# Third part of the split first expert weights: subtraction between the selection's halves, cast behind the next unit's row copies

## The chip, the cores and the metric

The kernel runs on one core of a Trainium2 chip. TensorE (PE) multiplies matrices, VectorE (DVE) and ScalarE (ACT) do the elementwise work, GpSimd (POOL) does a few root extractions and the row scatter and gather, and SyncE (SP) issues most DMAs. The engines run side by side, each in its own program order, and meet only at semaphores. The metric is the device time of one execution in microseconds (us), as the median of several runs.

## What is computed

A small language-model tower of two layers over 8 sequences of 1024 tokens with 64 features: token embeddings, attention of the normalized rows with themselves, a softmax-routed layer of 8 experts, a convolution with a state-space scan, and a layer of 64 experts of which each token takes two. Each step is added to the running rows `h`.

```python
h = _L0_tok_ref(x, ...)                         # tanh(concat(emb1[x // 128], emb2[x % 128]) @ W.T + b)
h = h + _L0_attn_ref(_layernorm(h, axis=-1))    # softmax(n n^T / 8) n
h = h + _L0_ffn_ref(_layernorm(h, axis=-1), ...)   # gelu, 8 experts, the largest gate picks one
h = h + _L1_attn_ref(_layernorm(h, axis=-1), ...)  # silu, 5-tap convolution, silu, scan over time
h = h + _L1_ffn_ref(_layernorm(h, axis=-1), ...)   # 64 experts, top 2
...
def _L1_ffn_ref(x, Wr, br, W1, b1, W2, b2):
    ...
    for e in range(E):
        h = jax.nn.relu(xf @ W1[e] + b1[e])
        y = h @ W2[e] + b2[e]
        out = out + combine[:, e:e + 1] * y
```

The change concerns `W1` of the last layer, 64 matrices of 64 x 128. For precision it is held as a sum of three bfloat16 parts: part 0 is the cast of `W1`, part 1 the cast of what part 0 leaves over, part 2 the cast of what both leave over.

## The kernel before

The work before the last layer goes in units, one per sequence, numbered 0 to 7. They are software-pipelined: in unit q, every engine works at the attention and the 8 experts of sequence q (`front`), at the state-space layer and the router logits of sequence q-1 (`back`), and at embedding and first norm of sequence q+1 (`pre`). Every engine has its own `unit` function, and the order of calls in it is the order of that engine's instructions: nothing reorders them later. In what follows, the **first half** of unit q runs from the start of PE's transposes of the state-space rows of sequence q-1 (`transposes(prev, 2)`, L713) to the transposition of the attention's context (L793). The **second half** runs from the scan (L1223) through the 8 experts to the next unit's L713.

First half, in order: PE transposes the normalized rows (L713), ACT copies them out (L543), PE multiplies them with the state-space input weights (L724), ACT loads the table for SiLU and applies it twice (L594), DVE runs the five-tap convolution over the result (L1214, L1215), ACT loads the table for Exp (L559), takes the last four exponentials of the attention (L559), and PE weighs rows with them (L755). Then ACT copies the sums (L567) and PE transposes them (L793).

Second half, where the change lands: PE multiplies eight tiles with the experts (L824). DVE multiplies each tile by its selection (L1187) and sums it over the experts (L1191), four tiles in `select(q, range(HALF))`, then the router logits of the sequence before (`logits(prev)`, L1245), then four tiles in `select(q, range(HALF, T))`, then `add_experts` (L1204, L1206), and goes on into the next unit with the norm of the state-space layer (L1081 to L1118), on which PE's L713 waits. A counter `d_done` tells PE which product has been taken out of a bank. ACT has the copies of the next unit's transposed rows there (`evacuate(q.after(), 0)`, L543) and then `selection(q)` (L589).

The weights come in four groups of 16 matrices, one group in each of units 0 to 3 (`SPLIT_UNITS`). A group is two tiles of 128 x 1024 (the last rows of `h_all`, and `w_stage`). ACT casts them into `moe_w1` (`weights_cast`, L608, two instructions per part), DVE subtracts the cast from them (`weights_rest`, L1145, two instructions per part, for parts 0 and 1). Part 0 is cast, subtracted, and part 1 cast, in unit q; the subtraction of part 1 and the cast of part 2 stand in the first half of unit q+1: on DVE ahead of the convolution, on ACT between SiLU and the last four exponentials. SP loads the next group into the two tiles when part 2 has been cast (L412, four DMAs).

`keep_warm` (L848) are multiplications on PE whose result is not used.

Of the kernel before, what the change touches and what calls it, by code (L numbers as in the profile page):

```python
# [59 lines left out]
def lm_tower(nc, a, out):  # L60
    ctx = ExitStack()
    with ctx:
# [200 lines left out]
        SPLIT_UNITS = range(EX // STAGE_E // 2)  # L263
# [33 lines left out]
        def parity(g):  # L297
            return g.n % 2

        def turn_bank(k):  # L300

            return k % 2
# [218 lines left out]
        def _(act):  # L521
# [13 lines left out]
            def evacuate(q, stage):  # L535
                s = parity(q)
                for k in range(TURNED[stage]):
                    act.wait_ge(tr_ready[stage], q.count(TURNED[stage], k + 1))
                    if stage == 0:
                        dst, src = (xt, xt_high, xt_low)[k][s][:, :], trp[turn_bank(k)][:, :].bitcast(F16)  # L540
                    else:
                        dst, src = xt[s][:, k * 512:(k + 1) * 512], trp[turn_bank(k)][:, :].bitcast(F16)[:, 0:512]
                    act.activation(dst, src, ACT.Copy).then_inc(xt_ready[stage], 1)  # L543
# [8 lines left out]
            def exponentials(q, batch, earlier=True):  # L552
                for i in range(batch * BATCH, (batch + 1) * BATCH):
                    act.wait_ge(s_ready, q.count(SJ, i + 1))
                    if i == 4 and not earlier:
                        act.wait_ge(wd_ready, CH)
                    if i >= 8 or earlier:
                        act.wait_ge(pv_done, q.count(SJ, i - 7))
                    act.activation(exps[i % 8], wide[i % 4][:, :], ACT.Exp, scale=D ** -0.5,  # L559
                                   accum_out=rowsum[:, i // T, i % T:i % T + 1]).then_inc(exp_done, 1)  # L560
# [30 lines left out]
            def silu1(q):  # L591
                for g in range(2):
                    act.wait_ge(u_ready, q.count(2, g + 1))
                    act.activation(up[:, parity(q), pad + g * 512:pad + (g + 1) * 512], trp[g][:, :], ACT.Silu,  # L594
                                   bias=ssm_col[:, 0:1]).then_inc(silu1_done, 1)
# [6 lines left out]
            def weights_cast(u, part):  # L602
                for b in range(2):
                    if part == 0:
                        act.wait_ge(w1_loaded[b], 32 * (u + 1))
                    else:
                        act.wait_ge(w1_rest, 2 * (PARTS - 1) * u + 2 * (part - 1) + b + 1)
                    act.activation(moe_w1[:, part, (2 * u + b) * STAGE_E:(2 * u + b + 1) * STAGE_E, :].rearrange("p e n -> p (e n)"), moe_w1f[b], ACT.Copy).then_inc(w1_cast, 1)  # L608
# [5 lines left out]
            def unit(q, front=True, back=True, pre=True):  # L614
                prev = q.before()
                if front:
                    for batch in range(3):
                        exponentials(q, batch, earlier=back)
                if back:
                    evacuate(prev, 2)  # L620
                    silu1(prev)
                if prev.n in SPLIT_UNITS:
                    weights_cast(prev.n, 2)
                if front:
                    exponentials(q, 3, earlier=back)
                    context_sums(q, 0)
                    context_sums(q, 1)
                if back:
                    silu2(prev)
                if pre:  # L630
                    tanh(q.after())
                if q.n in SPLIT_UNITS:
                    weights_cast(q.n, 0)
                if front:
                    evacuate(q, 1)
                    gelu(q)
                if back:
                    evacuate(prev, 3)
                    save_rows(prev)
                if front:  # L640
                    gate_exp(q)
                if q.n in SPLIT_UNITS:
                    weights_cast(q.n, 1)
                if pre:
                    evacuate(q.after(), 0)
                if front:
                    selection(q)

# [339 lines left out]
        def _(dve):  # L988
# [83 lines left out]
            def bc(ap, shape):  # L1072
                return ap.to_broadcast(shape)
# [20 lines left out]
            def root_there(n):  # L1094
                dve.wait_ge(root_ready, n)
# [46 lines left out]
            def weights_rest(u, part):  # L1142
                for b in range(2):
                    dve.wait_ge(w1_cast, 2 * PARTS * u + 2 * part + b + 1)
                    dve.tensor_tensor(moe_w1f[b], moe_w1f[b], moe_w1[:, part, (2 * u + b) * STAGE_E:(2 * u + b + 1) * STAGE_E, :].rearrange("p e n -> p (e n)"), ALU.subtract).then_inc(w1_rest, 1)  # L1145
# [35 lines left out]
            def select(q, tiles):  # L1181

                s = parity(q)

                def product(t):
                    dve.wait_ge(d_ready, q.count(T, t + 1))
                    return dve.tensor_tensor(dtmp[s][:, t % 2, :, :], wide[t % 4][:, :].rearrange("p (d e) -> p d e", d=D),  # L1187
                                             bc(selp[s][:, t, :].unsqueeze(1), [P, D, E8]), ALU.mult)

                def total(t):  # L1190
                    return dve.tensor_reduce(acc[:, t, :], dtmp[s][:, t % 2, :, :], AX, ALU.add)  # L1191

                for t in tiles[::2]:
                    lagging(product(t))
                    lagging(product(t + 1))
                    dve.sem_inc(d_done, 1)  # L1196
                    lagging(total(t))
                    dve.sem_inc(d_done, 1)
                    lagging(total(t + 1))
                all_done()  # L1200
# [81 lines left out]
            def unit(q, front=True, back=True, pre=True):  # L1282
                prev, s = q.before(), parity(q)
                pool_roots = q.n in ROOT_UNITS
                if back and q.n < SEQS:
                    dve.wait_ge(tr_ready[0], TURNED[0] * (q.n + 1))
                if back:
                    layernorm(2, prev, (lambda: top_values(prev.before()) if prev.n else None) if pool_roots else None)
                if back and 0 < prev.n != LAST - 1:
                    if not pool_roots:  # L1290
                        top_values(prev.before())
                    top_indices(prev.before())
                if pre:
                    one_hot(q.after())
                if prev.n in SPLIT_UNITS:
                    weights_rest(prev.n, 1)
                if back:
                    convolution(prev)
                if front:
                    context(q)  # L1300
                if pool_roots:
                    layernorm(1, q, lambda: scan(prev))
                elif back:
                    scan(prev)
                if front and not pool_roots:
                    layernorm(1, q)
                if back:
                    add_ssm(prev)
                    router_deviations(prev)
                if pool_roots:  # L1310
                    router_root = root_asked()
                    first_deviations(q.after())
                    first_root = root_asked()
                    root_there(router_root)
                    router_norm(prev)
                    root_there(first_root)
                    first_norm(q.after())
                else:
                    if back:
                        root(stat)  # L1320
                        router_norm(prev)
                    if pre:
                        first_deviations(q.after())
                        root(stat0)
                        first_norm(q.after())
                if q.n in SPLIT_UNITS:
                    weights_rest(q.n, 0)
                if front:
                    gate_maximum(q)
                if front:  # L1330
                    gate_choice(q)
                    select(q, range(HALF))
                if back:
                    logits(prev)
                if front:
                    select(q, range(HALF, T))
                    add_experts(q)
                if back and prev.n in (LAST - 2, LAST):
                    top_values(prev)
                    top_indices(prev)  # L1340
# [125 lines left out]
```

## Time and profile before

| | |
|---|---|
| median of 3 runs | 897.55 us (894.69 to 899.79) |
| the profiled execution | 904.03 us, its span 902.2 us |
| busy in the span | PE 642.5 us (71%), DVE 563.9 (63%), ACT 345.4 (38%), POOL 297.3 (33%) |
| subtractions L1145 | 16 of 1219 to 1226 ns |
| casts L608 | 24 of 1049 ns |

The page is one execution. In its units no engine is busy all the time: PE, DVE and ACT hand the work to each other, and which of them ends a wait changes several times per unit. So the change is read by stretches of a unit, one unit against another: units 5 and 6 have no part of the weights in their first halves, units 1 to 4 have.

The profile gives the granted clock of PE as a share: 1.00 is 2.4 GHz, 0.50 is 1.2 GHz.

### The profile page before, as it was taken

Reading aid. Unit: us, or ns where it says so; the run is one execution under the profiler, and the core shown is the slowest. Engines: PE = TensorE matmul, PEld = TensorE weight load, DVE = VectorE, ACT = ScalarE, POOL = GpSimd, SP = SyncE. Lnnn points to the kernel's source line nnn. Section 1 sums busy time; section 2 is a strip of 40 time slices with the busy share of each in tenths; the row PEclk is TensorE's granted clock in tenths of the full one; section 3 lists DMA queues with packets and bytes.
Section 4 is the critical chain, followed back from the end, with each engine's and each line's share of the span. In section 5 each row is a group of like instructions: output and inputs, shape, how many; then the busy total and the mean of one; then the engine's idle time right before and its main releaser. Section 6 shows DMA issues by size and latency. Waiting matters only on the chain.

```text
span 902.2 us, 14094 instructions
## 1 busy us (share of the span) xinstructions
PE 642.5 (71%) x4094; PEld 385.1 (43%) x4094; DVE 563.9 (63%) x1545; ACT 345.4 (38%) x769; POOL 297.3 (33%) x297
## 2 busy tenths in 40 slices
PE   2759899889899899999946488224699899970000
PEld 1335363453453553644621154122578677750000
DVE  4567689888778878888688787868522212243111
ACT  1543846655555537356313341202244344430000
POOL 1000020010010010200100577700577677757774
PEclk9979999999979999999786699555799989985555
DMA  4980300300300000000000020010245356532121
GB/s 108 386 162 0 70 1 1 70 1 1 71 1 12 12 1 1 1 1 1 1 0 1 18 117 27 23 27 6 66 131 130 116 114 132 133 105 59 41 44 29
DMA packets 80891, 50.17 MB, mean 56 GB/s; under 512 B 54720, under 2 KB 73536, under 8 KB 79680
## 3 DMA queue, kind: packets, MB, share of 16 engines
q1 hardware_dynamic: 70768, 40.84, 17.1%
q0 software_dynamic: 8192, 8.40, 4.0%
q8 instruction: 36, 0.59, 0.3%
q10 hardware_dynamic: 1872, 0.15, 0.2%
q14 instruction: 23, 0.19, 0.1%
HBM read 17.87 MB, written 23.10 MB: 45 GB/s over the span
## 4 chain that ended last, share of the span: by engine, by line
PE 44%; DVE 20%; POOL 14%; issue 8%; ACT 6%; SPq 5%; DMA 2%; DVEq 0%; POOLq 0%; ACTq 0%
PE wide L824 13%; POOL idx_all L514 7%; POOL xs_dram L502 7%; PE wide L724 5%; PE outp L755 5%; PE outp L970 4%; PE outp L813 4%; SPq L412 2%; PE trp L713 2%; PE outp L867 2%; DVE gst L1223 2%; ACT xt L543 2%; PE wide L745 2%; PE wide L747 2%; PE trp L793 2%
## 5 line engine op out<-in xcount | busy, mean ns | idle before, releaser
L502 POOL DMA_INDIRECT xs_dram<-xn_all,x_rows x128 | 128.8, 1006 | 150.3 <-DVEq L1385 111.9
L492 POOL TENSOR_TENSOR stat<-stat,neg_half 128x8 f32<-128x8 f32 x24 | 39.3, 1638 | 371.0 <-DVEq L1091 371.0
L824 PE MATMUL wide<-ffn_wd,ht 128*128 128x512 f32 x256 | 126.7, 636 | 0.9 <-DVEq L1196 0.9
L1431 DVE TENSOR_TENSOR ering<-outp,idx_all 128x64 f32<-128x64 f32 x256 | 40.2, 217 | 126.0 <-PE outp L970 101.9
L681 ACT ACTIVATE ht<-wide,moe_b 128x128 f32<-128x128 f32 x256 | 73.2, 368 | 114.3 <-PE wide L724 108.7
L543 ACT ACTIVATE xt<-trp 128x512 f16<-128x512 f16 (+1 forms) x56 | 34.2, 654 | 161.5 <-PE trp L713 161.5
L724 PE MATMUL wide<-ering,moe_w 128*128 128x128 f16 x768 | 83.2, 232 | 0.2
L970 PE MATMUL outp<-moe_w,ht 128*128 x512 | 71.5, 284 | 9.2 <-DVEq L1421 8.4
L724 PEld LDWEIGHTS wide<-ering,moe_w 128*128 x768 | 66.4, 101 | 20.2 <-issue 2.3
L514 POOL DMA_INDIRECT idx_all<-ys_dram,y_rows x64 | 64.2, 1003 | 26.9 <-issue 19.2
L970 PEld LDWEIGHTS outp<-moe_w,ht 128*128 128x128 f32 x512 | 63.5, 195 | 17.1 <-issue 10.6
L824 PEld LDWEIGHTS wide<-ffn_wd,ht 128*128 128x128 f32 x256 | 47.8, 199 | 47.0 <-issue 42.6
L514 POOL DMA_INDIRECT xn_all<-ys_dram,y_rows x64 | 60.6, 946 | 21.7 <-issue 19.2
L713 PE MATMUL trp<-ident,xs 128*128 128x128 f16 x384 | 31.9, 236 | 50.2 <-DVEq L1120 35.6
L713 PEld LDWEIGHTS trp<-ident,xs 128*128 128x128 f16 x384 | 26.5, 106 | 69.6 <-issue 68.1
L745 PE MATMUL wide<-hots,xt 128*128 128x512 f16 x128 | 51.4, 401 | 5.6 <-DVEq L1378 4.4
L747 PE MATMUL wide<-hots,xt 128*128 128x512 f16 x128 | 50.9, 398 | 0.0
L559 ACT ACTIVATE ering<-wide 128x512 f32<-128x512 f32 x64 | 37.4, 598 | 32.2 <-PE wide L747 32.2
L1443 DVE TENSOR_TENSOR idx_all<-idx_all,gates 128x512 f32<-128x512 f32 x8 | 5.5, 692 | 67.0 <-DMA idx_all<-ys_dram,y_rows 66.9
L1187 DVE TENSOR_TENSOR gst<-wide,selp 128x512 f32<-128x512 f32 x64 | 42.0, 684 | 8.2 <-PE wide L824 6.4
L1215 DVE SCALAR_TENSOR_TENSOR ht<-up,ssm_taps,ht 128x512 f32<-128x512 f32 x64 | 43.0, 743 | 0.0
L848 PE MATMUL wide<-ffn_w,ones 128*128 128x512 bf16 x169 | 42.4, 389 | 0.0
(217 smaller groups left out, 1152.3 us busy)
## 6 DMA issues: line engine op xcount, KB each, us to landing
xs_dram<-xn_all SPq DMA_DIRECT2D x8, 1024.0 KB, 10.8
ys_dram<-ering SPq DMA_DIRECT2D x64, 128.0 KB
idx_all<-idx_dram SPq DMA_DIRECT2D x8, 512.0 KB, 6.3
h_all<-in_L_ffn_W SPq DMA_DIRECT2D x8, 256.0 KB, 4.3
w_stage<-in_L_ffn_W SPq DMA_DIRECT2D x8, 256.0 KB, 5.6
xs_dram<-xn_all,x_rows POOLq DMA_INDIRECT x128
idx_all<-in_L_ffn_b SPq DMA_DIRECT2D x1, 2048.0 KB, 9.1
out<-h_all SPq DMA_DIRECT2D x8, 256.0 KB, 2.6
```

What stands on the lines that cost most here:

```text
L502: pool.indirect_dma_start(out=xs_dram[half][:, :], out_offset=bass.IndirectOffsetOnAxis(ap=x_rows[half][:, k, t:t + 1], axis=0), in_=xn_al ...
L514: pool.indirect_dma_start(out=yg[half][:, k, t, :], out_offset=None, in_=ys_dram[half][:, :], in_offset=bass.IndirectOffsetOnAxis(ap=y_row ...
L543: act.activation(dst, src, ACT.Copy).then_inc(xt_ready[stage], 1)
L681: last = act.activation(hbt[u][:, j * P:(j + 1) * P], wide[u][:, j * P:(j + 1) * P], ACT.Relu, bias=moe_b1[:, bass.ds(e, 1)])
L713: last = pe.transpose(trp[turn_bank(k)][:, :].bitcast(F16)[:, j * P:(j + 1) * P], rows_, ident16[:, :])
L724: last = pe.matmul(out_, moving if weights_move else w, w if weights_move else moving, start=(part == 0), stop=(part == PARTS - 1))
L745: pe.matmul(wide[i % 4][:, :], xt[s][:, m * P:(m + 1) * P], xt_high[s][:, g * 512:(g + 1) * 512], start=True, stop=False)
L747: pe.matmul(wide[i % 4][:, :], xt[s][:, m * P:(m + 1) * P], xt_low[s][:, g * 512:(g + 1) * 512], start=False, stop=True).then_inc(s_ready, 1)
L755: pe.matmul(outp[s if g == 0 else 1 - s][half, :], xn[s][:, m, 0:D], exps[i % 8], start=(m < 2), stop=(m >= T - 2)).then_inc(pv_done, 1)
L824: last = pe.matmul(wide[t % 4][:, :], ht[:, parity(q), c, t * P:(t + 1) * P], ffn_wd[:, c, :, :].rearrange("p d e -> p (d e)"), start=(c = ...
L970: last = pe.matmul(outp[o][:, j * D:(j + 1) * D], hbt[u][:, j * P:(j + 1) * P], moe_w2[:, bass.ds(e, 1), :].rearrange("p a n -> p (a n)"), ...
L1215: dve.scalar_tensor_tensor(dst, src, tap, dst, ALU.mult, ALU.add))
```

## The change

Both steps of part 2 move from the first half of unit q+1 to the second half of unit q. On DVE the two subtractions of part 1 now stand between `select(q, range(HALF))` and `logits(prev)`. On ACT the two casts of part 2 now stand behind `evacuate(q.after(), 0)` and ahead of `selection(q)`. Nothing else moves, and no instruction is added or removed; SP's list of DMAs is the same, but the loads of the next group, which wait for the cast of part 2, become free to start with it.

```diff
@@ -619,8 +619,6 @@
                 if back:
                     evacuate(prev, 2)
                     silu1(prev)
-                if prev.n in SPLIT_UNITS:
-                    weights_cast(prev.n, 2)
                 if front:
                     exponentials(q, 3, earlier=back)
                     context_sums(q, 0)
@@ -643,6 +641,8 @@
                     weights_cast(q.n, 1)
                 if pre:
                     evacuate(q.after(), 0)
+                if q.n in SPLIT_UNITS:
+                    weights_cast(q.n, 2)
                 if front:
                     selection(q)
 
@@ -1292,8 +1292,6 @@
                     top_indices(prev.before())
                 if pre:
                     one_hot(q.after())
-                if prev.n in SPLIT_UNITS:
-                    weights_rest(prev.n, 1)
                 if back:
                     convolution(prev)
                 if front:
@@ -1330,6 +1328,8 @@
                 if front:
                     gate_choice(q)
                     select(q, range(HALF))
+                if q.n in SPLIT_UNITS:
+                    weights_rest(q.n, 1)
                 if back:
                     logits(prev)
                 if front:
```

VectorE, second half of unit 1 (the same in units 2 and 3; in unit 0 without the logits): the piece of the difference between the two orders, where `h_all` and `w_stage` are the two tiles of weights and `moe_w` the cast.

```order
 L1187 TENSOR_TENSOR gst<-wide,selp 128x512 x2
 L1191 TENSOR_REDUCE xca<-gst 128x64 x2
+L1145 TENSOR_TENSOR h_all<-h_all,moe_w 128x1024
+L1145 TENSOR_TENSOR w_stage<-w_stage,moe_w 128x1024
 L1245 TENSOR_TENSOR up<-outp,moe_br 128x512
 L1187 TENSOR_TENSOR gst<-wide,selp 128x512 x2
```

The pair now stands ahead of the logits and of the second four tiles, and so ahead of everything that DVE does up to the rows for PE's next L713.

ScalarE, from the copies of the next unit's rows in unit 1 to the table for the last exponentials in unit 2, before:

```order
L543 ACTIVATE hots<-trp 128x1024 x2
L589 ACTIVATE selt<-outp 64x128
L559 ACTIVATE ering,rowsum<-wide 128x512 x4
L559 ACTIVATE idx_all,rowsum<-wide 128x512 x4
L559 ACTIVATE ering,rowsum<-wide 128x512 x4
L543 ACTIVATE xt<-trp 128x512 x2
L594 ACT_TABLE_LOAD
L594 ACTIVATE up<-trp,ssm_col 128x512 x2
L608 ACTIVATE moe_w<-h_all 128x1024
L608 ACTIVATE moe_w<-w_stage 128x1024
L559 ACT_TABLE_LOAD
```

and of the changed kernel, the same stretch:

```order
L543 ACTIVATE hots<-trp 128x1024 x2
L608 ACTIVATE moe_w<-h_all 128x1024
L608 ACTIVATE moe_w<-w_stage 128x1024
L589 ACTIVATE selt<-outp 64x128
L559 ACTIVATE ering,rowsum<-wide 128x512 x4
L559 ACTIVATE idx_all,rowsum<-wide 128x512 x4
L559 ACTIVATE ering,rowsum<-wide 128x512 x4
L543 ACTIVATE xt<-trp 128x512 x2
L594 ACT_TABLE_LOAD
L594 ACTIVATE up<-trp,ssm_col 128x512 x2
L559 ACT_TABLE_LOAD
```

The two casts no longer stand between SiLU and the exponentials; they stand in front of the copy of the transposed selection.

## Rows read from the trace of the kernel before

**Rows 1.** Windows: first halves of units 1, 2, 3 and 5.

```profile
core 0: us, PE busy (x) PEld busy (x) DVE busy (x) ACT busy (x) POOL busy (x), PEclk, DMA share, GB/s
97.39:108.93 11.54, 8.50 (x40) 2.98 (x38) 9.09 (x13) 10.35 (x19) 0.00 (x0) 1.00 0.48 93
158.63:170.62 11.99, 8.49 (x41) 2.98 (x39) 11.19 (x31) 10.58 (x19) 0.00 (x0) 1.00 0.48 100
220.32:233.94 13.62, 9.77 (x41) 3.30 (x39) 11.21 (x31) 10.58 (x19) 0.00 (x0) 0.87 0.52 111
...
350.26:359.91 9.65, 8.01 (x40) 3.06 (x38) 8.26 (x29) 8.46 (x17) 0.00 (x0) 1.00 0.01 3
```

**Rows 2.** Timeline of unit 2's first half: start, us, engine, line, [idle before <-releaser].

```profile
161.46 1.27 ACT L594 ACTIVATE up<-trp,ssm_col 128x512 f32<-128x512 f32 x2
161.62 1.23 DVE L1145 TENSOR_TENSOR h_all<-h_all,moe_w 128x1024 f32<-128x1024 f32 x1
162.88 1.06 ACT L608 ACTIVATE moe_w<-h_all 128x1024 bf16<-128x1024 f32 x1
163.90 0.87 DVE L1214 TENSOR_SCALAR ht<-up,ssm_taps 128x512 f32<-128x512 f32 x2
165.09 1.28 ACT L559 ACT_TABLE_LOAD   x1
167.12 2.81 PE L755 MATMUL outp<-idx_all,xn 128*64 128x512 f32 x8 [1.86 <-ACT idx_all L559]
```

**Rows 3.** Timeline, the same place in unit 5.

```profile
353.10 1.27 ACT L594 ACTIVATE up<-trp,ssm_col 128x512 f32<-128x512 f32 x2
354.38 1.28 ACT L559 ACT_TABLE_LOAD   x1
```

**Rows 4.** Timeline of unit 1's second half, VectorE, up to the rows for L713.

```profile
144.06 0.69 DVE L1245 TENSOR_TENSOR up<-outp,moe_br 128x512 f32<-128x512 f32 x1
144.79 1.29 DVE L1187 TENSOR_TENSOR gst<-wide,selp 128x512 f32<-128x512 f32 x2
147.18 1.50 DVE L1187 TENSOR_TENSOR gst<-wide,selp 128x512 f32<-128x512 f32 x2
157.62 0.76 DVE L1118 TENSOR_TENSOR xs<-xn,xs 128x256 f16<-128x256 f32 x2
```

**Rows 5.** Timeline of the same stretch, ScalarE and then TensorE.

```profile
140.15 1.93 ACT L543 ACTIVATE hots<-trp 128x1024 f16<-128x1024 f16 x2
148.02 0.27 ACT L589 ACTIVATE selt<-outp 64x128 f32<-64x128 f32 x1 [5.95 <-PE outp L832]
149.40 0.39 PE L745 MATMUL wide<-hots,xt 128*128 128x512 f16 x1
150.71 0.38 PE L745 MATMUL wide<-hots,xt 128*128 128x512 f16 x1
158.63 0.62 PE L713 MATMUL trp<-ident,xs 128*128 128x128 f16 x8
```

**Rows 6.** Timeline of unit 0's second half, VectorE's second four tiles.

```profile
81.59 0.69 DVE L1187 TENSOR_TENSOR gst<-wide,selp 128x512 f32<-128x512 f32 x1 [1.74 <-PE wide L824]
83.27 0.69 DVE L1187 TENSOR_TENSOR gst<-wide,selp 128x512 f32<-128x512 f32 x1 [1.00 <-PE wide L824]
86.71 0.69 DVE L1187 TENSOR_TENSOR gst<-wide,selp 128x512 f32<-128x512 f32 x1 [0.96 <-PE wide L824]
```

**Rows 7.** Windows: second halves of units 1, 3 and 5, columns as in rows 1.

```profile
116.21:158.63 42.42, 39.38 (x216) 20.20 (x214) 37.98 (x93) 21.62 (x44) 6.54 (x4) 1.00 0.00 1
...
241.22:287.76 46.54, 44.38 (x215) 23.23 (x214) 38.06 (x93) 21.73 (x44) 6.54 (x4) 0.89 0.00 1
...
367.18:408.73 41.55, 39.39 (x215) 20.21 (x214) 35.72 (x91) 18.65 (x40) 6.54 (x4) 1.00 0.00 1
```

**Rows 8.** Windows of 5 us, TensorE alone, in units 3 and 6: granted clock third from the end.

```profile
255.00:260.00 5.00, 5.00 (x19) 0.50 0.00 0
...
440.00:445.00 5.00, 5.00 (x18) 0.50 0.01 2
```

## The prediction

> **What bounds the kernel now.** I read three views, in this order: the windows of one stretch in several units, then the timelines of that stretch engine by engine, then the windows of single engines with the granted clock. The chain of waits alone does not help much here, because within a unit it passes from PE to ACT to DVE and back. The windows say where units differ. The first half takes 9.65 us in unit 5, which has no weights in it, and unit 6 repeats that number. It takes 11.54 us in unit 1, 11.99 in unit 2 (and the same in unit 4) and 13.62 in unit 3 [rows 1]. PE is busy for 8.0 to 8.5 us of it at full clock, so PE does not set the length; a chain through ACT does. The timeline shows the link: in unit 5 the table for Exp is loaded 1.28 us after SiLU starts [rows 3]. In unit 2 it is loaded 3.63 us after (161.46 to 165.09), because two casts stand between, and the first of them waits for DVE: SiLU ends at 162.73, the first subtraction at 162.85, the cast starts at 162.88 [rows 2]. PE then waits 1.86 us for the first of the late exponentials [rows 2]. So the two casts lie on the path that sets the end in the first halves of units 1 to 4. That is the place that the change empties. The place that it fills is the second half of units 0 to 3.
>
> **What is taken away.** The bound of each first half is unit 5's: the same instructions without the casts, and there DVE's convolution does not wait for a subtraction either. Unit 1 would lose 11.54 - 9.65 = 1.89 us, units 2 and 4 would lose 11.99 - 9.65 = 2.34 us each, and unit 3 would lose 3.97 us, of which 13.62 - 11.99 = 1.63 us is the lower clock of that one stretch (0.87 [rows 1]) and 2.34 the casts. At full clock this is 1.89 + 3 x 2.34 = 8.9 us in all. The pair of subtractions, 2.28 us from its start to the next instruction (161.62 to 163.90 [rows 2]), goes from DVE ahead of the convolution; it costs only what it holds the cast for (0.15 us in unit 2, 162.73 to 162.88), and that is inside the differences above.
>
> **What is added on ACT.** Two casts, 165.09 - 162.88 = 2.21 us, stand now ahead of the selection. ACT is done with the copies of the next rows at 142.08 in unit 1 and then idles 5.95 us until the selection at 148.02 [rows 5]. The subtractions that release the casts would start at 144.06, where the logits start now [rows 4], so the first ends at 145.3, the second at 146.4, and the casts end at about 147.5. That is 0.5 us before the selection wants ACT: the cover holds, narrowly, and I cost the casts at 0. If it did not hold, selection, expert biases and PE's next scores would be late by what is over, a few tenths per unit.
>
> **What is added on SP.** The four loads of the next group wait for the part-2 casts and so start some 15 us earlier. They now run in the first halves (DMA share 0.48 to 0.52 there against 0.01 in unit 5 [rows 1]) and move into second halves whose DMA share is 0.00 [rows 7]; the four index loads behind them in SP's list wait for DVE's one-hot of the next unit and keep their time. Today the loads have landed when the second half starts (share 0.00), which is when the casts of part 0 run, so earlier loads gain nothing. Cost 0 either way.
>
> **What is added on DVE.** This is the price. In unit 1 the pair takes 2.28 us at 144.06, and behind it stand logits, four tiles, the expert sums, and the norm whose rows PE's L713 waits for. DVE is nearly the bound there: of the second four tiles only the last pair waits for PE, 1.50 us instead of the 1.29 of a pair that does not wait, so 0.21 us is slack [rows 4]. DVE comes to L1118 later by 2.28 - 0.21 = 2.07 us. Now L1118's first half is done at 158.0 and its second at 158.4, while PE reaches L713 at 158.63 out of its own queue [rows 4, 5]; with a tenth for the signal PE had about 0.5 us in hand. So L713 starts 2.07 - 0.5 = 1.57, say 1.6 us late, and all of the first half behind it too. Unit 2's rows repeat unit 1's. In unit 0 PE is the slower one: DVE waits 1.74, 1.00 and 0.96 us for it [rows 6], 3.70 us in all, which takes up the whole pair: cost 0. In unit 3 PE ran at the lower clock in the second half (0.89 mean [rows 7], 0.50 in the middle [rows 8]), so DVE waited longer for it and the cost is less there, between 0 and 1.6 us; at full clock it is that of unit 1. I take 1.6, since the drop of the clock is not a property of unit 3: unit 6 has one without any weights [rows 8].
> The counter for PE's scores is not a second price. The pair puts off the last product from about 148.7 to 150.8; the first score starts at 149.40 and needs only the fifth product, the fourth starts at 150.71 and needs the last [rows 5]. That is 0.1 to 0.2 us on one score, for which I count nothing, since ACT takes the scores one by one and comes to the fourth last.
>
> **The sum at full clock.** Unit 1: -1.89. Units 2, 3 and 4: -2.34 + 1.6 = -0.74 each, -2.2 together. In all -4.1 us. On the profiled execution, 904.03 us with a span of 902.2, that is 899.9. By that execution's own clock (unit 3's first half 1.63 us better, unit 4's start up to 1.6 less late) it is between -4.1 - 1.6 = -5.7 and -7.3, in the middle -6.5. This execution is 6.5 us above the median of the runs, more than a run's spread, and the half-clock stretches account for that order of time: unit 3's second half alone took 46.54 against 42.42 us [rows 7]. So I set the full-clock sum on the median: 897.55 - 4.1 = **893.4 us**, 0.46% faster.
>
> **The clock.** The rows show that PE's grant falls from 1.00 to 0.50 in some units and not in others with the same instructions: unit 3 and unit 6 in the expert layer [rows 8], not unit 1 or 5 [rows 7]. Which unit is hit is thus not fixed by the program, and the change shifts all later units by 2 to 4 us. I take the number of such falls as unchanged on average; one costs about 4.1 us (46.54 - 42.42 [rows 7]), so one more or less is as large as the whole effect, and the median of several runs evens out only a part of it.
> The Trainium skill speaks against this change: by "TensorE: Matmul & The Clock Gate", section "HAM oscillation — how this bites in real kernels", a PE that stands and waits between bursts can fall back to half its clock and start the next burst slow. The trace agrees as far as unit 3 goes: there the fall to 0.87 follows on waits of PE in that half [rows 1]; units 1 and 2 had the same waits and kept 1.00.
>
> **Rivals.**
> (a) The subtraction's new place is free, because PE or POOL is later than I read: then the full 8.9 us show, 888.7. For it: DVE waits for PE in unit 0 [rows 6]. Against: only 0.21 us of waiting in unit 1 [rows 4]. A gain of 6.5 us, 891.1, as by the profiled execution's own clock, is the nearer form of this.
> (b) The new wait lowers the clock. In units 2 to 4 PE now stands 1.6 us ahead of L713. If each of the three first halves then runs as unit 3's did, it costs 3 x 1.63 = 4.9 us: 893.4 + 4.9 = 898.3, no change. For it: unit 3. Against: the wait of 1.86 us that goes was longer, and two of three units kept their clock with it.
> (c) Slower: the shift of the units brings falls into the expert layers of units 1, 2 and 5, which escaped, without freeing units 3 and 6. Price 4.1 us each, 12.3 in all: 905.7. It turns slower than before from one fall more (893.4 + 4.1 = 897.5) on, and by over 0.5% from three. For it: the same instructions do both. Against: before has as many chances as after.
> (d) The change does not do what it says: the casts slip behind the selection's time by more than 0.5 us and hold PE. At 1 us in three units that is 3 us: 896.4.
>
> **How the numbers follow.** About 0.5% is what a measurement can tell from no change, 893.06 here, and my forecast lies 0.3 us beside that bound. Forecast as computed, with its spread by the clock of about 3 us: 0.54, split nearly evenly, 0.24 faster and 0.30 no change. (a) with either number: 0.24, all but 0.01 of it faster. (b) 0.10, no change. (c) 0.08, slower. (d) 0.04, no change. Together: faster 0.47, no change 0.45, slower 0.08. The range leaves out half of (c), the full form of (a) and the ends of the clock's spread: 888.5 to 898.8. The forecast's own range, where it alone holds, is 890.5 to 896.5.
>
> **What would show it.** Right: first halves of units 1 to 4 near 9.65 us, counted from L713, with the Exp table 1.3 us behind SiLU; L713 of units 2, 3 and 4 waiting about 1.6 us for DVE's rows, that of unit 1 not at all; second halves of units 1 and 2 at about 44 us; casts in the 5.95 us gap with the selection not late. Wrong: a wait of PE for L713 under 0.5 us (then (a)); a clock under 1.00 in those first halves (then (b)); PE waiting for the selection (then (d)). It would all be wrong if the first halves stayed at 12 us, because the convolution or the scan takes the casts' place as what ends last.

## The result and the profile after

| | before | changed |
|---|---|---|
| median of 4 runs each | 898.67 us (894.69 to 903.86) | 888.76 us (887.91 to 888.99) |
| the profiled execution | 904.03 us | 888.69 us |
| span | 902.2 us | 886.8 us |

The ratio is 0.9877, with a 95% interval of 0.9832 to 0.9923: faster by about 10 us where 4.1 were forecast. Timed again later, 7 runs of the changed kernel against 30 of before, the ratio was 0.9912 (0.9881 to 0.9943), 890.48 against 899.37 us. So the gain is 8.9 to 9.9 us by the medians, over twice the forecast. A run more than 1.5% above the fastest of its kernel counts as slow and is left out of every ratio and spread here (such as 908.50 of before and 906.03 of after_fill).

The first halves of units 1, 2, 3, 4 and 5, which answer to [rows 1] (us of the stretch, busy time by engine, granted clock, DMA share):

```profile
core 0: us, PE busy (x) PEld busy (x) DVE busy (x) ACT busy (x) POOL busy (x), PEclk, DMA share, GB/s
98.24:107.88 9.64, 8.00 (x40) 3.06 (x38) 6.06 (x11) 8.45 (x17) 0.00 (x0) 1.00 0.16 54
159.25:168.87 9.62, 8.09 (x38) 3.06 (x38) 8.39 (x30) 8.45 (x17) 0.00 (x0) 1.00 0.17 56
220.24:230.82 10.58, 9.05 (x39) 3.36 (x39) 8.41 (x30) 8.57 (x17) 0.00 (x0) 0.84 0.23 50
282.18:291.81 9.63, 8.10 (x39) 3.07 (x39) 8.40 (x30) 8.46 (x17) 0.00 (x0) 1.00 0.18 54
340.62:350.26 9.64, 8.00 (x40) 3.05 (x38) 8.24 (x29) 8.45 (x17) 0.00 (x0) 1.00 0.01 3
```

Units 1, 2 and 4 now take what unit 5 takes. Unit 3 is 0.96 us longer, and its clock is 0.84. In the second half of unit 1 and the start of unit 2 the timeline reads (ACT, then DVE and PE, answering to [rows 2, 4, 5]):

```profile
144.28 1.06 ACT L608 ACTIVATE moe_w<-h_all 128x1024 bf16<-128x1024 f32 x1 [3.25 <-DVE h_all L1145]
145.41 1.06 ACT L608 ACTIVATE moe_w<-w_stage 128x1024 bf16<-128x1024 f32 x1
146.97 0.27 ACT L589 ACTIVATE selt<-outp 64x128 f32<-64x128 f32 x1 [0.50 <-PE outp L832]
...
158.62 0.75 DVE L1118 TENSOR_TENSOR xs<-xn,xs 128x256 f16<-128x256 f32 x2
159.25 0.72 PE L713 MATMUL trp<-ident,xs 128*128 128x128 f16 x8 [1.54 <-DVEq L1120]
...
162.06 1.26 ACT L594 ACTIVATE up<-trp,ssm_col 128x512 f32<-128x512 f32 x2
163.35 1.28 ACT L559 ACT_TABLE_LOAD   x1
```

The casts lie in ACT's gap and leave 0.50 us of it; the table for Exp follows SiLU after 1.29 us instead of 3.63; and PE now waits 1.54 us for DVE's rows, a wait that before did not have. The second halves of units 1, 3, 4 and 5 answer to [rows 7], the last line, of unit 6, runs only to PE's last transposes ahead of the fifth tile:

```profile
115.16:159.25 44.09, 39.50 (x216) 20.19 (x215) 40.02 (x94) 23.72 (x46) 6.53 (x4) 1.00 0.13 25
...
238.10:282.18 44.08, 39.50 (x216) 20.18 (x214) 40.01 (x94) 23.71 (x46) 6.53 (x4) 1.00 0.00 1
299.09:340.62 41.53, 39.37 (x215) 20.21 (x214) 35.71 (x91) 18.63 (x40) 6.53 (x4) 1.00 0.00 1
357.54:399.08 41.54, 39.38 (x215) 20.21 (x214) 35.72 (x91) 18.63 (x40) 6.54 (x4) 1.00 0.00 1
416.00:439.26 23.26, 21.46 (x148) 13.41 (x147) 19.48 (x52) 9.48 (x14) 4.89 (x3) 1.00 0.00 1
```

The clock is 1.00 in all of them. Before it was 0.89 in unit 3 [rows 7] and fell to 0.50 in units 3 and 6 [rows 8]. The same stretches of before, unit 4's second half and unit 6's:

```profile
307.03:350.26 43.23, 41.07 (x215) 20.80 (x213) 35.70 (x91) 18.65 (x40) 6.54 (x4) 0.96 0.00 1
425.65:453.92 28.27, 26.47 (x149) 16.36 (x148) 20.16 (x53) 9.49 (x14) 4.90 (x3) 0.82 0.00 1
```

**Where the 15.3 us between the two profiled executions went.** The order of the work gave 11.54 - 9.64 = 1.90 us in unit 1. In unit 2 it gave 2.37 in the first half and took 1.67 in the second half ahead of it (44.09 against 42.42 [rows 7]), net 0.7; units 3 and 4 are the same once the clock is taken out. Together 1.9 + 3 x 0.7 = 4.0 us. The clock gave the rest: unit 3's second half had 46.54 - 42.42 = 4.1 us of it before, unit 4's 43.23 - 41.53 = 1.7, unit 6's 28.27 - 23.26 = 5.0, and the two first halves of unit 3 differ by another 0.7. That is 11.5 us; in unit 0 the changed kernel was 0.9 us later, since its clock happened to rise later there (the first L755 starts at 38.13 us instead of 37.26, ahead of anything that was moved), and behind unit 6 it gained 0.7; with these two the sum is 15.3.

So the part that was worked out came as forecast (4.0 for 4.1), and the part that was set to zero on average did not stay at zero. The experiments ask why.

### The profile page after: what moved, and what is told of

It is laid out like the page before. It is cut to its first block, busy times and chain, and to the rows that moved or that the text cites. A ratio compares the mean times of both kernels' runs of the same rounds, so it can differ in the third digit from the quotient of the medians.

```text
span 886.8 us, 14094 instructions
## 1 busy us (share of the span) xinstructions
PE 628.9 (71%) x4094; PEld 379.2 (43%) x4094; DVE 564.2 (64%) x1545; ACT 345.8 (39%) x769; POOL 295.4 (33%) x297
## 4 chain that ended last, share of the span: by engine, by line
PE 29%; DVE 15%; POOL 14%; issue 7%; ACT 3%; DMA 1%; DVEq 0%; POOLq 0%; ACTq 0%
POOL idx_all L514 7%; POOL xs_dram L502 7%; PE wide L824 6%; PE wide L724 5%; PE outp L970 4%; PE outp L755 3%; PE outp L813 2%; PE outp L867 1%; ACT xt L543 1%; PE trp L713 1%; PE trp L724 1%; PE wide L745 1%; PE trp L957 1%; DVE gst L1223 1%; DVE ht L1346 1%
## 5 line engine op out<-in xcount | busy, mean ns | idle before, releaser
L824 PE MATMUL wide<-ffn_wd,ht 128*128 128x512 f32 x256 | 118.9, 603 | 0.9 <-DVEq L1196 0.9
L713 PE MATMUL trp<-ident,xs 128*128 128x128 f16 x384 | 31.3, 232 | 57.9 <-DVEq L1120 40.7
L824 PEld LDWEIGHTS wide<-ffn_wd,ht 128*128 128x128 f32 x256 | 45.7, 190 | 44.8 <-issue 41.4
L713 PEld LDWEIGHTS trp<-ident,xs 128*128 128x128 f16 x384 | 25.7, 103 | 76.5 <-issue 74.6
```

Source lines behind the costliest of these rows:

```text
L713: last = pe.transpose(trp[turn_bank(k)][:, :].bitcast(F16)[:, j * P:(j + 1) * P], rows_, ident16[:, :])
L824: last = pe.matmul(wide[t % 4][:, :], ht[:, parity(q), c, t * P:(t + 1) * P], ffn_wd[:, c, :, :].rearrange("p d e -> p (d e)"), start=(c = ...
```

## The experiments

In what follows a **long fall** of the clock is one in the expert layer that costs 4 to 5 us, as in units 3 and 6 of before (one in part costs less, as the 1.7 us of unit 4), and a **short fall** one in a first half that costs 1.0 to 1.6 us.

Three theories on the long falls. **A**: what counts is at what time a unit comes, and the change moved the units. **B**: the wait of PE ahead of L755, which the change takes away, brings the falls on. **C**, formed from the runs up to around_conv: a short fall in a unit's first half, at the new wait ahead of L713, puts the unit off and so keeps the long fall away. Medians and ratios to the kernel before:

| run | median us (lowest to highest, runs) | ratio (95%) |
|---|---|---|
| after_again | 890.48 (888.87 to 895.45, 7) | 0.9912 (0.9881 to 0.9943) |
| sub_only | 903.84 (898.15 to 907.34, 12) | 1.0047 (1.0022 to 1.0071) |
| before_warm | 897.50 (893.85 to 898.49, 12) | 0.9989 (0.9968 to 1.0011) |
| before_shift | 899.82 (895.70 to 905.21, 12) | 0.9989 (0.9960 to 1.0019) |
| after_shift | 891.93 (890.41 to 898.11, 12) | 0.9924 (0.9894 to 0.9954) |
| after_warm | 892.22 (890.61 to 894.03, 12) | 0.9937 (0.9912 to 0.9962) |
| around_conv | 892.57 (888.04 to 895.97, 12) | 0.9932 (0.9898 to 0.9967) |
| around_conv_warm | 885.65 (882.67 to 886.20, 6) | 0.9849 (0.9805 to 0.9893) |
| after_fill | 890.38 (888.10 to 900.45, 7) | 0.9926 (0.9884 to 0.9968) |
| after_shift12 | 891.65 (890.95 to 892.32, 7) | 0.9919 (0.9887 to 0.9950) |
| around_conv_light | 890.84 (888.28 to 896.82, 9) | 0.9921 (0.9888 to 0.9954) |

The kernel before, timed beside them, lay at 899.37 (the first four rows), 897.98 (the next four) and 899.48 (the last three).

**after_again: the spread of the changed kernel.** No edit.

> The changed kernel once more, unaltered, for its spread. The program part of the change came out as forecast (about 4 us); another 10 us of the profiled difference are falls of PE's granted clock in the expert layers of units 3, 4 and 6 before, which the changed kernel's profile does not have. Theory A (where the unit's narrow multiplications come in time decides, and that place is free to vary from run to run): some of the five runs lie above 892. Theory B (the wait of PE in the first halves, which the change shortens or moves, brings the falls on, so they are gone for good): all five runs within 1 us of 888.8.

Five runs lie between 888.9 and 890.6, two at 892.2 and 895.5. The profile repeats the first one: one short fall in unit 3's first half, none in an expert layer. Before spread over 894.9 to 904.4 us. The two high runs are what A allowed for, and B's forecast of all runs within 1 us of 888.8 failed. The spreads suggest that the kernel before loses several microseconds in all its runs (891.6 would be its time with units 1 to 6 at full clock, below) and the changed one in few.

**sub_only: the price alone.** The edit against the changed kernel:

```diff
+                if prev.n in SPLIT_UNITS:
+                    weights_cast(prev.n, 2)
                 if front:
                     exponentials(q, 3, earlier=back)
 ...
-                if q.n in SPLIT_UNITS:
-                    weights_cast(q.n, 2)
                 if front:
                     selection(q)
```

> One part alone: the subtraction of part 1 at its new place, the cast of part 2 back at its old place between SiLU and the last exponentials. The price without most of the gain: units 2 to 4 wait 1.5 us for L713 and keep a first half of about 11.5 (the cast no longer waits for DVE), unit 1 keeps 11.5. At full clock that is before without falls (904.0 - 12.4 = 891.6) + 3 x 1.1 = 895. Theory A: 895 plus whatever falls its own place in time brings, 0 to 12. Theory B: the wait ahead of L755 is kept, so the falls of before stay: about 902, with the clock under 1.00 in some expert layers.

It is slower than before by 4.5 us, against 895 at full clock. PE waits for L713 and, with the casts back in their place, the first half is long again (unit 4 here, timeline and window):

```profile
290.56 0.72 PE L713 MATMUL trp<-ident,xs 128*128 128x128 f16 x8 [1.54 <-DVEq L1120]
...
298.58 2.81 PE L755 MATMUL outp<-idx_all,xn 128*64 128x512 f32 x8 [1.41 <-ACT idx_all L559]
```

```profile
290.56:302.08 11.52, 8.58 (x39) 2.98 (x39) 9.06 (x30) 10.36 (x19) 0.00 (x0) 1.00 0.17 46
```

The two terms of the forecast are there apart: 1.54 us for the subtraction's new place, 11.52 - 9.65 = 1.87 us for the casts' old one. The 9 us above 895 are falls of the clock: two long ones in the profile, in unit 2, which before did not hit, and unit 4, which it hit only in part, and short ones in the first halves of units 2 and 3.

```profile
187.90:192.90 5.00, 4.70 (x26) 0.92 0.00 0
192.90:197.90 5.00, 5.00 (x19) 0.50 0.00 0
321.00:326.00 5.00, 5.00 (x17) 0.59 0.01 3
326.00:331.00 5.00, 5.00 (x16) 0.50 0.00 0
```

**before_warm and after_warm: the expert layer's falls taken away.**

```diff
                 for t in tiles:
+                    if t % 2 == 0:
+                        pe.matmul(trp[0][:, :], ones[:, :], ffn_w1[:, 0:2, :].rearrange("p a n -> p (a n)"), start=True, stop=True)
                     for c in range(CH):
                         last = pe.matmul(outp[s][:, t * E8:(t + 1) * E8], ...)
```

> The kernel before with four multiplications of 512 columns added among the gate logits of each unit (L813, 8 columns each), whose result is not used. They cost 0.86 us of PE per unit, of which 0.3 lies in a wait, so about 4 us in seven units. Theory A and B both: if the falls in the expert layers begin while L813's narrow multiplications run, these are gone, the clock there is 1.00 in all units, and the time is 892 + 4 = 896, with a small spread. If the lost time was not the clock's (a third cause, such as the earlier loads of the weights), the time is 898.7 + 4 = 903.

> The changed kernel with the four multiplications of 512 columns among the gate logits that took the falls away in before_warm. There they cost 0.15 us per unit in units 1 to 3, whose second half DVE sets, and 0.6 in units 5 and 6. Theory A: nothing to save in runs without falls, so 889 + 1.7 to 3.6 = 891 to 892.5, with the clock at 1.00 in every expert layer. Theory B: the same. Against before_warm (897.5) it measures the change with the expert layer's falls taken out of both: 897.5 - 4.0 to -5 = 893.

In before_warm the expert layers of all units run at full clock (windows of TensorE alone, units 3, 4 and 6, where before had its falls [rows 8]):

```profile
255.00:260.00 5.00, 5.00 (x26) 1.00 0.00 0
315.00:320.00 5.00, 5.00 (x35) 1.00 0.01 3
435.00:440.00 5.00, 5.00 (x27) 1.00 0.01 2
```

So the falls have to do with the narrow multiplications of the gate logits: with a few wide ones among them the granted clock stays at 1.00. The added work also puts each unit off a little, but a lucky place in time is unlikely to narrow the spread of 12 runs so: those above 899 are gone. The median is 897.5, not the 896 of the expectation, but clear of the 903 of "not the clock". What the extra work costs and what it saves nearly cancel in the kernel before. after_warm came where its expectation put it, 892.22. The two were not timed beside each other; by their ratios to before the change is worth 0.9937 / 0.9989 = 0.9948, 4.7 us, with both kernels so treated (5.3 by the bare medians). In their profiles units 1 to 4, from L713 of unit 1 to that of unit 5, take 247.90 and 244.09 us, 3.8 apart, with one short fall against two. That is the effect of the order of the work with most of the clock's taken out, near the 4.0 of the rows. The other 4 us or so of the gain are the falls that the changed kernel does not have.

**before_shift, after_shift, after_shift12: every later unit put off once.** Eight (or twelve) unused multiplications at the start of unit 1.

```diff
                     xt_there(q, 0)
+                    if q.n == 1:
+                        for _ in range(8):
+                            pe.matmul(trp[0][:, :], ones[:, :], ffn_w1[:, 0:2, :].rearrange("p a n -> p (a n)"), start=True, stop=True)
                     attention(q, back, back)
```

> The kernel before with all later units put off once by 1.7 us: eight multiplications of 512 columns on PE at the start of unit 1, result not used. Nothing else differs. Theory A: other units are hit, and the median moves by other than 1.7 us (anything from 893 to 905), if the place in time is fixed by the program; by 1.7 us with the same spread, if it varies from run to run anyway. Theory B: the falls follow from the same waits, so the median is 898.7 + 1.7 = 900.4 and the falls lie in units 3, 4 and 6 again.

> The changed kernel with all later units put off once by 1.7 us, by the same eight unused multiplications at the start of unit 1 as in before_shift. Theory A, now sharper: in the profiles so far the clock falls in a unit's expert layer or not by when the unit comes, and the changed kernel's units 1 to 6 all come at a time that escapes. 1.7 us later unit 1 and some of units 2 to 4 should be hit: 889 + 1.7 + 8 to 14 = 899 to 905, with granted clocks of 0.50 in those expert layers. Theory B (the change took away the cause of the falls): 889 + 1.7 = 891, and no fall in an expert layer.

> The changed kernel with all later units put off by 2.6 us (twelve unused multiplications at the start of unit 1) instead of 1.7. Theory C: short falls in the first halves of some of units 2 to 4, none in the expert layers of those: 889.8 + 2.6 = 892.4 with at most one long fall, in unit 1, 5 or 6, which have no such wait. Theory A: the place in time decides, so one of the shifts must bring long falls: 896 or more.

The kernel before, so shifted, has its long falls in units 1, 2 (in part) and 3 instead of 3, 4 (in part) and 6:

```profile
130.00:135.00 5.00, 5.00 (x20) 0.55 0.01 3
135.00:140.00 5.00, 5.00 (x13) 0.50 0.01 2
195.00:200.00 5.00, 5.00 (x21) 0.66 0.00 0
260.00:265.00 5.00, 5.00 (x17) 0.52 0.00 0
```

No order was changed, only the time of the units (unit 1's L713 comes at 98.92 us instead of 97.39), and other units are hit: that speaks for A and against B, by which units 3, 4 and 6 were to be hit again. One profile of a kernel is one draw, though, and the median hardly moved. Before itself also speaks against B: its unit 6 has no casts and no such wait in its first half, and yet a long fall. The changed kernel refutes A's sharper form: with both shifts the median rose by about the work added (1.5 and 1.2 us over 890.48, for 1.7 and 2.6), and no expert layer has a fall in either profile (two of after_shift's twelve runs, at 895.9 and 898.1, may have had one). That is also what B forecast for after_shift, 891 and no fall. What the profiles have are short falls in first halves, in units 2 and 4 with eight and in unit 3 with twelve multiplications (windows of after_shift, then of after_shift12):

```profile
160.00:165.00 5.00, 3.66 (x15) 0.70 0.01 3
285.00:290.00 5.00, 4.88 (x16) 0.67 0.31 74
310.00:315.00 5.00, 4.70 (x28) 1.00 0.02 5
```

```profile
220.00:225.00 5.00, 2.62 (x17) 0.87 0.00 2
225.00:230.00 5.00, 5.00 (x20) 0.78 0.48 102
305.00:310.00 5.00, 4.53 (x32) 1.00 0.00 0
```

after_shift and around_conv gave theory C; after_shift12 came as C then forecast it, with 891.65 us for 892.4, a short fall and no long one.

**after_fill: the new wait of PE filled with work.**

```diff
                 if back:
+                    for _ in range(7 if q.n in (2, 3, 4) else 0):
+                        pe.matmul(trp[0][:, :], ones[:, :], ffn_w1[:, 0:2, :].rearrange("p a n -> p (a n)"), start=True, stop=True)
                     transposes(q.before(), 2)
```

> The changed kernel with PE's wait of 1.54 us ahead of L713 in units 2 to 4 filled with seven multiplications whose result is not used. The order and the times of all other work stay. Theory C (new): in the changed kernel a unit that would be hit in its expert layer first has a short fall in its first half, at that wait, which costs about 1 us and puts the unit off, out of reach of the long fall of 4 us. Then, with the wait filled, the short falls are gone and long ones come in some of units 1 to 6: 888 + 4 to 8 = 892 to 896, with granted clocks of 0.50 in expert layers. Theory A (only the units' places in time count, the short falls play no part): no falls at all, 889.8 - 1 = 888.8, with small spread.

Nothing but PE's wait is gone; units 1 to 3 come within 0.3 us of the changed kernel's times, and unit 4 comes 1.2 us earlier, as unit 3 has no short fall. No first half has a short fall, and long falls are back, in unit 4 (in part) and unit 6:

```profile
220.00:225.00 5.00, 4.16 (x25) 1.00 0.07 25
...
310.00:315.00 5.00, 5.00 (x21) 0.71 0.00 0
...
430.00:435.00 5.00, 5.00 (x19) 0.50 0.01 2
435.00:440.00 5.00, 5.00 (x15) 0.58 0.00 0
```

C expected 892 to 896 with falls in expert layers, A 888.8 with a small spread. The profile (894.55 us) is as C has it; the times do not decide. Four of the seven runs lie at 888.1 to 890.4, the other three at 894.2, 894.6 and 900.5; the median, 890.38, is the changed kernel's 890.48, and the two ratios overlap (0.9884 to 0.9968, 0.9881 to 0.9943). So the run fits C and does not show it. What it does rule out is that the earlier loads of the weights keep the falls off: this kernel has them as well.

**around_conv, around_conv_warm, around_conv_light: the casts away, without the price.** DVE has 1.3 us free ahead of the convolution and as much behind it, ACT 3.5 us behind the second SiLU. So one subtraction goes to each side of the convolution, and the casts follow SiLU; `weights_cast(q.n, 0)` moves behind the GELUs.

```diff
                 if back:
                     silu2(prev)
+                if prev.n in SPLIT_UNITS:
+                    weights_cast(prev.n, 2)
                 if pre:
                     tanh(q.after())
-                if q.n in SPLIT_UNITS:
-                    weights_cast(q.n, 0)
 ...
                     gelu(q)
+                if q.n in SPLIT_UNITS:
+                    weights_cast(q.n, 0)
 ...
-                    weights_rest(prev.n, 1)
+                    weights_rest(prev.n, 1, range(1))
                 if back:
                     convolution(prev)
+                if prev.n in SPLIT_UNITS:
+                    weights_rest(prev.n, 1, range(1, 2))
```

> Another place for part 2, from the rows: one subtraction ahead of the convolution and one behind it, where DVE has 1.3 us free on each side in unit 5; the cast of part 2 behind the second SiLU, where ACT waits 3.5 us; the cast of part 0 behind the GELUs, since the loads now come later. DVE's norm is then not held and PE does not wait 1.54 us for L713 in units 2 to 4: the full 8.9 us at full clock instead of 4.0. Without falls in the expert layers 888.8 - 4.6 = 884; Theory A: plus 4 for each unit that is hit, since all units come at other times, so 884 to 896. If DVE's free time is less than read, first halves are longer than 9.65 by up to 1 us.

> around_conv with the four multiplications among the gate logits: the full gain with the falls of the expert layers taken out. 884 + 0.15 to 0.6 in each of 7 units = 886 to 888, clock 1.00 in the expert layers of units 1 to 6, small spread. If it is not below the changed kernel, the wait of 1.54 us did not cost what I take it to.

> around_conv_warm with two multiplications among the gate logits per unit instead of four. Half the cost, so 885.7 - 1 to 1.5 = 884.5 if the falls of the expert layers stay away; 888 to 893, as without any (892.6), if two are too few.

The order works as read: the first half of unit 2 takes 9.65 us and PE does not wait for DVE at L713. Yet the median is 892.57, no better than the changed kernel, because two expert layers, of units 2 and 4, run at half the clock:

```profile
156.00:165.65 9.65, 8.01 (x41) 1.00 0.01 2
185.00:190.00 5.00, 5.00 (x20) 0.54 0.00 0
190.00:195.00 5.00, 5.00 (x15) 0.50 0.00 0
305.00:310.00 5.00, 4.70 (x22) 0.83 0.01 2
310.00:315.00 5.00, 5.00 (x19) 0.50 0.02 3
```

This refutes B: the wait ahead of L755 is not there in this kernel, and the falls are. It fits C: without the wait ahead of L713 and its short falls the long ones come. It fits A as well, whose forecast was 884 and 4 for each unit that is hit, 892 with two. With the four wide multiplications per unit the falls go (the same windows of around_conv_warm):

```profile
185.00:190.00 5.00, 5.00 (x33) 1.00 0.00 0
190.00:195.00 5.00, 5.00 (x42) 1.00 0.00 0
305.00:310.00 5.00, 5.00 (x28) 1.00 0.00 0
310.00:315.00 5.00, 5.00 (x42) 1.00 0.00 0
```

and the median is 885.65, the best of all kernels here, 0.9849 of before, with all six runs between 882.7 and 886.2. Against after_warm, which has the same added work, it is 6.6 us less; the three waits, 1.45 us each in after_warm, account for some 4.4 of that and the short falls, of which after_warm's profile has two, for about 2. Two wide multiplications per unit are too few: around_conv_light measured 890.84, and its profile has a long fall in unit 5 and one in part in unit 1:

```profile
125.00:130.00 5.00, 5.00 (x21) 0.66 0.00 0
365.00:370.00 5.00, 5.00 (x19) 0.52 0.00 0
```

## Why the prediction was right in its order and wrong in its size

- **What is taken away** was right. First halves were to be 9.65 us and are 9.62 to 9.64 where the clock is full.
- **What is added on ACT** was right: the casts were to end 0.5 us before the selection, and 0.50 us is left.
- **What is added on DVE** was right: L713 of units 2 to 4 was to be 1.6 us late; the second half is 1.67 longer, PE waits 1.54. Unit 1 pays nothing, since PE was the slower one in unit 0.
- **What is added on SP** cost nothing, as forecast: the four loads behind unit 1's group start at 145.36 us instead of 163.96, and the sum of the stretches leaves nothing for them.
- **The sum at full clock**, 4.1 us, stands as 4.0 in the rows. The measurement with the expert layers' falls removed, 4.7 us, agrees within its noise.
- **The step that failed** is in the part on the clock: "I take the number of such falls as unchanged on average". That term was put at 0 and measured 11.5 us between the two profiled executions, and 4 to 6 us between the medians (8.9 to 9.9 in all, less 4.0 to 4.7). The argument for it, that the same instructions fall in one unit and not in another, so that the program does not fix which, was only half right. Which units are hit did change with their time alone (one profile, before_shift), but the program bears on how many: before has long falls in both its profiles (before, before_shift), the changed order in none of four.
- **"So I set the full-clock sum on the median: 897.55 - 4.1"** was the right subtraction from the wrong base: the median of before holds long falls too. With units 1 to 6 at full clock, before would take 904.0 less its falls of 1.6 + 4.1 + 1.7 + 5.0, some 891.6 us; less 4.0 and with one short fall of 1.0 that is 888.6, and the changed kernel's profiled execution took 888.69. This only closes the account, since the terms come from these two profiles, and the 0.9 and 0.7 us of unit 0 and of the end cancel in it.
- **Luck.** 888.76 lies in the wide range, 888.5 to 898.8, by 0.3 us, and outside the forecast's own, 890.5 to 896.5. Nothing in the working lets falls go, so that it lies in the wide range is luck. By its text that range leaves out (a)'s full form, but 888.7 is inside it.
- **The rivals.** (a) hit the time, with 888.7 for its full form (888.76 measured) and 891.1 for the nearer one (890.48 timed again), but by luck: DVE's new work is not free, and the wait of PE for L713, which was to be under 0.5 us if (a) held, is 1.54. (b), a fall at the new wait, happened in one of three units, at 1.0 us instead of 1.6. It was priced as a loss alone; whether it also saves, as C has it, is open. (c) had the right unit price, 4.1 us, and the wrong sign. (d) did not happen.
- The Trainium skill, "TensorE: Matmul & The Clock Gate", section "HAM oscillation — how this bites in real kernels", says that a wait between bursts lets PE fall to half its clock. The trace agrees in unit 3's first half (0.84), behind a wait of 1.54 us; units 2 and 4 had the same wait and kept 1.00. The wait did not decide the time, though: filled in after_fill, it gave no better median (890.38 against 890.48 for the changed kernel, not timed side by side), and the long falls come where PE is busy 4.7 to 5.0 of every 5 us.

What stays open is why the changed order escapes the long falls, and whether the short fall has a part in that. For C stand the four profiles of the changed kernel's order with the wait at L713 (two unshifted, two shifted), all with short falls and none with a long one, and the two with that wait filled or gone (after_fill, around_conv), which have long ones. Against a simple form of it stands sub_only: it has the wait, and its unit 2 had a short fall and then a long one. Unit 3 of before had both too (0.87 in its first half [rows 1], then 0.50 [rows 8]), and so had unit 3 of before_shift (0.66 from 235 to 240 us, then 0.52 in the row above). So a short fall alone does not keep the long one off; in these three the units come at yet other times, and A's part, the time at which a unit comes, remains in it. A delay of 1 us without a fall, which would separate the two, was not tried.

## What to carry to other kernels

Read a step's cost twice, in the stretch it leaves and in the stretch it enters, against units of the same kernel that do not have the step; here that gave each term to a tenth of a microsecond. Then ask how much of the baseline is the clock's: a time with half-clock stretches in it is no base for a sum at full clock, and a change that moves units in time can move those stretches as well. Where narrow multiplications stand in a row, a few wide ones among them can be worth more than the move itself; here they paid 7 us in the order without waits, 2 in the kernel before, and nothing in the changed one.

## What the runs showed that was not expected

- Putting all units off by 1.7 us, with no other edit, gave, in one profile of each kernel, long falls in units 1 to 3 instead of 3, 4 and 6, while the median stayed (899.82 against 899.37).
- Filling a wait of 1.54 us on PE brought nothing: the runs lay at 887.9 to 895.5 with it (11 runs), and at 888.1 to 900.5 with the wait filled (7 runs), and the profile had long falls in place of a short one.
- An order that saves another 4.6 us by its rows (around_conv) measured no gain over the changed kernel, 892.57, until four multiplications per unit, 0.86 us of unused work each time, brought it to 885.65.
